# Twelve row maxima of tile 2 taken among the second half's query products, POOL's rounding of the output weights in four, and the expert stage in another order

### Which function is being tuned?

```python
x = hidden_states                                             # (1, 1024, 512)
x = x + layernorm(memory_attention(layernorm(x)))             # elu(q)+1, retrieved = num/den, then Wo
x = x + layernorm(gated_ffn(layernorm(x)))                    # RMS norm, silu(g)*u, 1792 wide
x = x + layernorm(attention(layernorm(x)))
x = x + layernorm(experts(layernorm(x)))

def attention(h):                     # 32 query heads of 16, one key and value head
    qkv = h @ Wqkv
    scores = einsum("bqhd,bkd->bhqk", q, k) * 16 ** -0.5
    scores = where(pos_k <= pos_q, scores + slopes * (pos_k - pos_q), -1e30)
    probs = softmax(scores)
    return einsum("bhqk,bkd->bqhd", probs, v).reshape(B, S, H) @ Wo

def experts(x):                       # 28 experts of rank 8, the best two of each token
    base = x @ base_W.T
    logits = x @ gate_W.T
    top_vals, top_idx = top_k(logits, 2)
    gate_full = zeros(N, 28).at[rows, top_idx].add(softmax(top_vals))
    h = einsum("nd,erd->ner", x, lora_A) * (gate_full * 2.0)[:, :, None]
    return base + einsum("ner,eor->no", h, lora_B)
```

### What does the change do?

Twelve of tile 2's 32 pieces of row maxima are taken among the query products of the second half: six behind the third chunk, six behind the fourth, there with tile 1's shift transposition three pieces before the end. The key's low part of the second half is taken before the query chunk's low part instead of behind it. POOL rounds the output weights in four pieces of one 128-row block each, and those who wait for them wait for four. In the expert stage, the transposition of the gated values moves from the odd slot to the even slot of the next tile, between L3 and O3; the adapter product, the statistics, the scale and the delta each come one tile earlier; POOL takes the add of one tile before the scale of the next; DVE takes the last tile's add; the gates are cut in two with the low part of the previous tile's transposed values between; and there are two slots fewer.

```diff
--- before.py
+++ after.py
@@ -62,6 +62,7 @@
 VW = 32
 S1_BUFS, S2_BUFS, P_BUFS = 3, 3, 12
 LEAD, DELAY = 3, 3
+EARLY_THIRD = 12
 
 NE, RANK, SCALING = 28, 8, 2.0
 ER = NE * RANK
@@ -140,8 +141,11 @@
 
     first = [(0, n) for n in range(len(score_pieces(0)) + 1)]
     second = [(1, n) for n in range(len(score_pieces(1)))]
-    return [first[0:4] + second[0:2], first[4:6] + second[2:6], first[6:8] + second[6:10] + first[8:],
-            second[10:]]
+    third = [(2, n) for n in range(len(score_pieces(2)))]
+    return [first[0:4] + second[0:2], first[4:6] + second[2:6],
+            first[6:8] + second[6:10] + first[8:] + third[0:EARLY_THIRD // 2],
+            second[10:] + third[EARLY_THIRD // 2:EARLY_THIRD - DELAY] + [(1, len(second))]
+            + third[EARLY_THIRD - DELAY:EARLY_THIRD]]
 
 
 def row_maxima_order():
@@ -151,7 +155,8 @@
 
 
     order = sum(early_maxima_order(), [])
-    for t in range(2, NT):
+    order += [(2, n) for n in range(EARLY_THIRD, len(score_pieces(2)))]
+    for t in range(3, NT):
         items = [(t, n) for n in range(len(score_pieces(t)))]
         order += items[:DELAY] + [(t - 1, len(score_pieces(t - 1)))] + items[DELAY:]
     order.append((NT - 1, len(score_pieces(NT - 1))))
@@ -172,7 +177,7 @@
 
     slots = [[t, kb, p, None, None, None] for t in range(NT) for p in range(2) for kb in range(t + 1)]
     scores = len(slots)
-    for e in range(2 * (NT + 3)):
+    for e in range(2 * (NT + 2)):
         slots.append([None, None, None, None, None, e])
     for slot in slots:
         slot[3] = [[] for g in range(4)]
@@ -577,7 +582,7 @@
             for t in range(2, NT):
                 shift_rows_in(t)
                 if t == 2:
-                    sp.wait_ge(wo1_ready, 1)
+                    sp.wait_ge(wo1_ready, KC)
                     sp.wait_ge(v_turned, 2)
                     for k in range(2):
                         sp.dma_start(we_raw[:, k, :], A["we"][k]).then_inc(we_in[k], 16)
@@ -838,9 +843,9 @@
             pre_lo(2, 7)
             q_low(3)
             for f in range(CHUNKS):
-                q_low(CHUNKS + f)
                 if f == 1:
                     k_low(1)
+                q_low(CHUNKS + f)
                 early_maxima(f)
 
 
@@ -877,6 +882,8 @@
                 dve.tensor_tensor(prob[:, t, 0:1], top[:, t, 1:2], top[:, t, 0:1], ALU.subtract).then_inc(gap_ready, 1)
                 link(dve.max_index(topi[:, t, :], top[:, t, :], l))
                 link(dve.tensor_copy(top[:, t, 0:2], topi[:, t, 0:2]))
+
+            def gates_on(t):
                 dve.wait_ge(gap_exp, t + 1)
                 pr = prob[:, t, :]
 
@@ -904,11 +911,18 @@
                 if e % 2 == 0:
                     if i < NT:
                         gates(i)
-                else:
-                    if 3 <= i:
-                        post_stats(3, i - 3, O3[(i - 3) % 4])
                     if 1 <= i <= NT:
                         h_low(i - 1)
+                    if i < NT:
+                        gates_on(i)
+                else:
+                    if 1 <= i <= NT:
+                        post_stats(3, i - 1, O3[(i - 1) % 4])
+                    if i == NT + 1:
+                        dve.wait_ge(x_ready[3], NT - 1)
+                        dve.wait_ge(delta_ready[3], NT)
+                        dve.tensor_tensor(x[:, NT - 1, :], x[:, NT - 1, :], delta_of(3, NT - 1), ALU.add)\
+                           .then_inc(x_ready[3], 1)
 
             for t, kb, p, after, steps_back, e in slots:
                 for g in range(4):
@@ -1110,18 +1124,17 @@
             def experts(e):
                 i = e // 2
                 if e % 2 == 0:
-                    if i < NT:
-                        act.wait_ge(gap_ready, i + 1)
-                        act.activation(prob[:, i, 1:2], prob[:, i, 0:1], ACT.Exp).then_inc(gap_exp, 1)
-                else:
                     if 1 <= i <= NT:
                         t = i - 1
                         act.wait_ge(ht_done, t + 1)
                         if t >= 2:
                             act.wait_ge(y_done[3], t - 1)
                         split_hi(ht_hi[:, t % 2], HT[0:ER // 2, :].rearrange("p (c n) -> p c n", c=2), ht_hi_ready)
-                    if 3 <= i:
-                        post_apply(3, i - 3, O3[(i - 3) % 4])
+                    if i < NT:
+                        act.wait_ge(gap_ready, i + 1)
+                        act.activation(prob[:, i, 1:2], prob[:, i, 0:1], ACT.Exp).then_inc(gap_exp, 1)
+                elif 2 <= i:
+                    post_apply(3, i - 2, O3[(i - 2) % 4])
 
             batch = 0
             for t, kb, p, after, steps_back, e in slots:
@@ -1264,9 +1277,10 @@
             pool.wait_ge(q_done, 2 * CHUNKS)
             for f in range(CHUNKS):
                 pool.wait_ge(q_in[f], 48)
-            pool.tensor_copy(wo1_hi[:], wo1_raw[:]).then_inc(wo1_hi_ready, 1)
-            pool.wait_ge(wo1_hi_ready, 1)
-            pool.tensor_tensor(wo1_lo[:], wo1_raw[:], f32(wo1_hi[:]), ALU.subtract).then_inc(wo1_ready, 1)
+            for k in range(KC):
+                pool.tensor_copy(wo1_hi[:, k], wo1_raw[:, k]).then_inc(wo1_hi_ready, 1)
+                pool.wait_ge(wo1_hi_ready, k + 1)
+                pool.tensor_tensor(wo1_lo[:, k], wo1_raw[:, k], f32(wo1_hi[:, k]), ALU.subtract).then_inc(wo1_ready, 1)
 
             def expert_weights(k):
                 pool.wait_ge(we_in[k % 2], 16 + 16 * (k // 2 + 1))
@@ -1299,9 +1313,12 @@
                             pre_scale(3, u)
                             if u == 6:
                                 adapter_weights(1)
-                if e is not None and e % 2 and e // 2 >= 3:
-                    post_scale(3, e // 2 - 3)
-                    add(3, e // 2 - 3)
+                if e is not None and e % 2:
+                    i = e // 2
+                    if 2 <= i <= NT:
+                        add(3, i - 2)
+                    if 1 <= i <= NT:
+                        post_scale(3, i - 1)
 
 
         @block.tensor
@@ -1596,7 +1613,7 @@
                     if k == 0:
                         pe.wait_ge(bg_a_read, t + 1)
                         if t == 0:
-                            pe.wait_ge(wo1_ready, 1)
+                            pe.wait_ge(wo1_ready, KC)
                     ins = product(BG, at_hi[:, k], at_lo[:, k], wo1_hi[:, k], wo1_lo[:, k], k == 0, k == KC - 1)
                     if k == KC - 1:
                         ins.then_inc(y_done[2], 1)
@@ -1606,24 +1623,33 @@
                     pre_turn(3, t)
 
             def experts(e):
-                i = e // 2
-                if e % 2 == 0 and i < NT:
-                    pe.wait_ge(nt_ready[3], i + 1)
-                    hi, lo = tile_transpose(3, i)
-                    if i == 0:
-                        pe.wait_ge(we_ready, KC)
-                    if i >= 2:
-                        pe.wait_ge(hs_ready, i - 1)
-                    for k in range(KC):
-                        ins = product(L3[i % 2], hi[:, k], lo[:, k], we_hi[:, k, HID:], we_lo[:, k, HID:],
-                                      k == 0, k == KC - 1)
-                    ins.then_inc(l3_done, 1)
-                    if i >= 4:
-                        pe.wait_ge(delta_ready[3], i - 3)
-                    for k in range(KC):
-                        product(O3[i % 4], hi[:, k], lo[:, k], we_hi[:, k, 0:HID], we_lo[:, k, 0:HID], k == 0, False)
-                if e % 2 and 2 <= i < NT + 2:
-                    t = i - 2
+                i, t = e // 2, e // 2 - 1
+                if e % 2 == 0:
+                    if i < NT:
+                        pe.wait_ge(nt_ready[3], i + 1)
+                        hi, lo = tile_transpose(3, i)
+                        if i == 0:
+                            pe.wait_ge(we_ready, KC)
+                        if i >= 2:
+                            pe.wait_ge(hs_ready, i - 1)
+                        for k in range(KC):
+                            ins = product(L3[i % 2], hi[:, k], lo[:, k], we_hi[:, k, HID:], we_lo[:, k, HID:],
+                                          k == 0, k == KC - 1)
+                        ins.then_inc(l3_done, 1)
+                    if 0 <= t < NT:
+                        pe.wait_ge(hs_ready, t + 1)
+                        if t:
+                            pe.wait_ge(ht_ready, t)
+                        for c in range(2):
+                            ins = turn(HT[0:ER // 2, c * P:(c + 1) * P],
+                                       hs[:, t % 2, c * (ER // 2):(c + 1) * (ER // 2)])
+                        ins.then_inc(ht_done, 1)
+                    if i < NT:
+                        if i >= 4:
+                            pe.wait_ge(delta_ready[3], i - 3)
+                        for k in range(KC):
+                            product(O3[i % 4], hi[:, k], lo[:, k], we_hi[:, k, 0:HID], we_lo[:, k, 0:HID], k == 0, False)
+                elif 0 <= t < NT:
                     pe.wait_ge(ht_ready, t + 1)
```

(8 more changed lines are left out.)

### What did one profiled run look like?

The page is one execution under the profiler, slowest core; times in us unless marked ns, Lnnn a source line. Parts: engine busy times, 40 slices in busy tenths (PEclk is TensorE's granted clock), DMA queues, the critical chain, the costliest instruction groups (busy, mean ns, idle before and its releaser), DMA issues.

```text
span 787.3 us, 9699 instructions
## 1 busy us (share of the span) xinstructions
PE 747.1 (95%) x3570; PEld 516.8 (66%) x3570; DVE 452.2 (57%) x1016; ACT 360.8 (46%) x606; POOL 265.2 (34%) x210
## 2 busy tenths in 40 slices
PE   6999998999999999999988999999999999999894
PEld 4568887888888888788775455555555454445773
DVE  5778765421121326313668888778887886254654
ACT  3535556333343433332412355555565656784112
POOL 2755556643467755432403001202102012030224
PEclk9999999999999999999998999999999999999998
DMA  8821001432223232210981920001000000000011
GB/s 331 357 81 41 1 1 40 165 140 104 81 86 116 87 114 81 80 41 4 158 114 23 127 57 3 1 3 52 2 1 2 3 0 14 1 1 1 1 40 67
DMA packets 15988, 51.55 MB, mean 65 GB/s; under 512 B 2435, under 2 KB 3331, under 8 KB 14534
## 3 DMA queue, kind: packets, MB, share of 16 engines
q1 hardware_dynamic: 15942, 50.95, 23.1%
HBM read 41.11 MB, written 2.10 MB: 55 GB/s over the span
## 4 chain that ended last, share of the span: by engine, by line
PE 83%; DVE 10%; ACT 2%; POOL 2%; issue 2%; DMA 0%; POOLq 0%; SPq 0%; DVEq 0%
PE psum L1311 10%; PE psum L1312 9%; PE psum L1313 9%; PE psum L1557 8%; PE psum L1471 8%; PE psum L1569 8%; PE psum L1342 7%; PE psum L1344 6%; PE psum L1343 6%; PE psum L1316 4%; DVE rowmax L795 2%; DVE psum L791 2%; PE psum L1560 2%; PE psum L1480 1%; PE psum L1482 1%
## 5 line engine op out<-in xcount | busy, mean ns | idle before, releaser
L1136 ACT ACTIVATE probs<-psum 128x512 f32<-128x512 f32 x288 | 160.9, 603 | 100.0 <-PE psum L1557 60.8
L1155 POOL TENSOR_TENSOR rstd<-ve,mhalf 128x1 f32<-128x1 f32 x64 | 37.5, 585 | 346.7 <-DVE ve L617 338.2
L1471 PE MATMUL psum<-kt,qt 112*128 112x512 f32 (+3 forms) x384 | 131.4, 400 | 5.7 <-DVE rowmax L795 3.9
L795 DVE TENSOR_REDUCE rowmax<-psum 128x1 f32<-128x512 f32 (+2 forms) x176 | 113.2, 685 | 20.2 <-PE psum L1471 11.0
L1190 POOL TENSOR_TENSOR wf_lo<-wf_raw,wf_hi 128x1536 fp32r<-128x1536 f32 x28 | 98.1, 3503 | 74.4 <-ACT wf_hi L928 74.3
L1557 PE MATMUL psum<-qt,kt 112*128 112x512 f32 x288 | 120.8, 441 | 0.4 <-ACT probs L1136 0.4
L1557 PEld LDWEIGHTS psum<-qt,kt 112*128 112x128 f32 x288 | 53.8, 191 | 61.3 <-ACT probs L1136 49.1
L689 DVE TENSOR_TENSOR hid<-silu,psum 128x512 f32<-128x512 f32 x28 | 19.2, 687 | 127.3 <-PE psum L1344 116.3
L1471 PEld LDWEIGHTS psum<-kt,qt 112*128 112x128 f32 x384 | 70.7, 195 | 32.1 <-DVE rowmax L791 12.5
L791 DVE CUSTOM_DVE_ANT_0 psum<-psum,late 128x512 f32<-128x512 f32 (+1 forms) x128 | 77.6, 647 | 19.3 <-PE psum L1471 18.5
L1342 PE MATMUL psum<-mt_hi,wf_hi 128*128 128x512 f32 x224 | 87.6, 391 | 0.3 <-PE psum L1313 0.3
(11 more groups left out here) (157 smaller groups left out, 1303.5 us busy)
## 6 DMA issues: line engine op xcount, KB each, us to landing
wf_raw<-in_wf SPq DMA_DIRECT2D x28, 768.0 KB, 4.3
wo_raw<-in_wo SPq DMA_DIRECT2D x9, 1024.0 KB, 11.3
x<-in_x SPq DMA_DIRECT2D x8, 256.0 KB, 10.2
wq_raw<-in_wq SPq DMA_DIRECT2D x8, 256.0 KB, 4.7
qt<-qh SPq DMA_DIRECT2D x8, 256.0 KB, 11.3
qt<-mt_hi SPq DMA_DIRECT2D x8, 256.0 KB, 11.7
out<-x SPq DMA_DIRECT2D x8, 256.0 KB, 2.0
we_raw<-in_we SPq DMA_DIRECT2D x4, 382.0 KB, 5.2
```

What stands on the lines that cost most here:

```text
L795: dve.tensor_reduce(rowmax[:, b, part, q, j:j + nh], s1_bank(use)[:, 0:nh * kw].rearrange("p (h k) -> p h k", h=nh), X, ALU.max)\
L1136: act.activation(probs[:, use % P_BUFS, :], s2_bank(use), ACT.Exp).then_inc(p_ready, 1)
L1471: ins = pe.matmul(dst[:, i * kw:(i + 1) * kw], qt[0:STK, j + i, cols(t)], kt[:, q, k0:k0 + kw], start=(i == 0), stop=not diagonal, skip_gr ...
```

### How fast was the old version?

| | before |
|---|---|
| time, median of 3 runs | 790.31 us (789.39 to 791.58) |
| the profiled execution: its time | 789.94 us |
| its span in the trace | 787.3 us |
| PE busy | 747.1 us (95%) |
| DVE busy | 452.2 us (57%) |
| ACT busy | 360.8 us (46%) |
| POOL busy | 265.2 us (34%) |
| chain that ended last, by engine | PE 83%, DVE 10%, ACT 2%, POOL 2%, issue 2% |

### Faster or slower?

The kernel now needs 1.5% less time.

The kernel after the change takes 778.15 us (median of 4 runs, 776.8 to 780.28), against 790.63 us for the kernel before (789.39 to 791.58). The ratio is 0.9845, with a 95% interval of 0.9819 to 0.9872. The profiled execution took 778.07 us; its span is 776.2 us, 11.1 us less than the 787.3 us before.

What follows compares the result with a forecast made beforehand. The prediction took the last stage's end as bound by a drain, not TensorE's sum, and the second half's stretch by DVE maxima. 790.3 - 8.5 (stage) - 0.5 (key's low part) = 781.3 us, between 777.5 and 785.5.

Steps and rivals of the forecast that it cites:

- The stage's gain: Last stage: two to three passes and most delta waits go, against about 2 us of new serial end; 8.5 us taken.
- The drain: Last stage's end, set by norm passes of about 3.04 us per tile; two to three go, 6.1 to 9.1 us.
- POOL's order: Last stage: POOL takes each tile's add ahead of the next tile's scale, so a tile costs about 3.04 us.
- TensorE's waits for delta: Last stage: deltas that free O3 come a slot earlier, so most of TensorE's 3.7 us of waits goes.
- The new serial end of tile 7: Last stage: turn, rounding, low part and adapter of tile 7 run serially, costing about 2 us.
- The early maxima: Second half's products: twelve DVE pieces add 6 us before the first exponentials and leave a later DVE-bound stretch; even.
- The key's low part first: Second half: key's low parts (1.41 us, on the chain) go before the query's, running in a gap; 0.5 to 1.4 us.
- The rounding in four: POOL's rounding of the output weights in four pieces has much slack; gain nothing.
- The other way: Early pieces cost 6 us unreturned, DVE's last-stage order stalls TensorE about 0.8 us per tile; 792.5 us, slower 0.04.

### Why was the prediction right?

The forecast was 781.3 us, and 778.15 us was measured: the direction and the range held, and the gain was underestimated (9.0 us forecast, 12.5 us between the medians, 11.1 us between the two traces). The main cause is the place of the norm in the expert stage. Before, a tile's statistics came one slot pair behind its adapter product, so the deltas that free the four base-product banks came late. TensorE waited 3.7 us for them, and behind its last product a backlog of norms was left on POOL. With only the norm moved into the adapter product's slot, the stage shrank from 69.6 to 61.8 us (1.6 us of it the clock, see below); with the whole new order it is 58.5 us. That the sum came out so near is partly luck. The forecast put 6.1 to 9.1 us behind TensorE's last product, where 3.0 us were, and on TensorE's side at most 3.7 us of waits less 2 us for a new serial end, where 8.1 us were: one term too large covered for another that was too small.

- **The stage's gain, forecast 8.5 us.** It is 11.1 us in the pair of traces. 1.6 us of this are a clock at half speed, which the traced execution of the kernel before shows near 747 us and which was absent in one of the kernel with the attention's edits alone, where the old expert stage had the same waits (68.0 us for the stage); 9.5 us remain. Both effects that the forecast named, the drain and the deltas that free the banks, are there; their sizes were the other way round.
- **The drain (the norms left to POOL behind TensorE's last product), forecast as two to three passes of 3.04 us, 6.1 to 9.1 us.** This term was too large. Behind the last adapter product stood 9.2 us before (778.1 to 787.3 us) and stand 6.2 us now (770.0 to 776.2 us): 3.0 us less. The forecast read the row of POOL passes from 771.55 us on as following TensorE's work, but TensorE worked on until 778.1 us, so most of those passes were hidden behind it. The 3.0 us are POOL's lateness, since the last statistics began at 778.17 us and their scale at 781.74 us, 3.57 us later, for 1.18 us now; and the last add, 0.69 us on DVE for 1.26 us on POOL.
- **POOL's order.** The forecast blamed that POOL takes a tile's add before the next tile's scale. This order is the same in both kernels; only the statistics reach POOL earlier, so that the queue is empty when the last ones come.
- **TensorE's waits for delta, 3.7 us, forecast as mostly gone.** TensorE's side was the larger part, and larger than these waits: TensorE's last product ends 8.1 us earlier, or 6.5 us without the clock. The waits for delta went from 3.7 us to nothing, the one for tile 7's rounded attention output from 1.2 us to nothing (an adapter product fills it now), and those for the transposed values' low part from 1.9 to 1.3 us: 5.5 us. The trace counts a wait from the modelled end of a matmul, and the first product behind a wait takes 0.34 us to the next start where 0.23 us is usual, so the 1.0 us that is left is of the size of such refills; these were not measured by themselves.
- **The new serial end of tile 7 (its values are turned, rounded and split before the last adapter product), forecast at 2 us.** It is a wait of 1.3 us, and it replaces two of 0.9 us each. So it cost nothing. Most of it is not the splitting: DVE first takes the statistics of the tile before (766.87 to 767.97 us), and only then the low part that TensorE waits for.
- **The early maxima, forecast as even.** In this pair of traces it is even at the end, but by another way. They cost 3.0 us up to the first output copy (the key's low part's gain included), not 6, and by the third copy they had paid back 4.4 us. The cost varies (the first copy starts at 437.4 to 438.5 us in the three traces without them and at 440.4 to 443.3 us in the three with them), the gain hardly: the second copy follows the first by 5.1 us in all three with them, by 8.6 to 8.9 us without. Then TensorE waited 1.3 us for tile 2's shift rows, which lay 12 us behind the second half's query loads; the loads start later now (433.25 us for 429.73 us), because in the queue they follow tile 1's shift rows. With two of the four query chunks loaded earlier, that wait was gone and the last output copy came 1.05 us earlier (716.63 for 717.68 us, one trace each). The attention's edits alone measured a ratio of 0.9971 (0.9942 to 1.0), so whether they gain a little is open.
- **The key's low part first, forecast at 0.5 to 1.4 us.** It ran in a gap, as said: 401.25 us for 403.91 us, and the maxima behind it began at 404.29 us for 405.36 us. From the start of the maxima ahead of it to those behind it takes 6.7 us in the three traces with this order and 8.2 to 8.6 us in the three without, so it saved about 1.5 us there. What of that is left at the end can't be told from the maxima's share.
- **The rounding in four, forecast at nothing.** It wasn't tried alone; no wait for the output weights is in the traces.

The other way, to 792.5 us, would have needed the cut gates to stall TensorE; from 742 to 752 us it is busy all the time. It also needed the stretch that the early maxima leave to be at a low clock and to give nothing back. The clock was low there, 0.76 to 0.83 granted from 437 to 447 us in the three traces without the early maxima, but with them it is 0.96 to 1.00, and the stretch gave back 4.4 us.

What the remaining 3.3 us of the reorder consist of was not taken apart by a run. They are the difference between the norm moved alone (61.8 us) and the whole new order (58.5 us). The two traces place them: TensorE's last product ends 2.7 us earlier (52.4 us behind the last output copy for 55.1), with a wait of 1.3 us for a low part and one of 1.2 us for tile 7's attention output gone, and the last add on DVE saves 0.6 us.

### What carries over to other kernels?

Where banks are reused in turn, the step that frees a bank belongs in the slot in which its data is complete: here one slot pair of delay in the norms, which run on other engines, cost 6.2 us of a stage of 68.0 us. Don't size a drain by the chain of the last engine alone; look when the engine ahead of it ends, for passes that lie beside its work are not the end's price. Work that is moved forward is paid back only if the data that the following step needs also arrives earlier, so look at what its loads queue behind.

### What did the runs show of the hardware?

Small transfers wait for large ones that the same queue issued before them: rows of 8 KB took 12.0 to 13.0 us to land when 3 MB of query loads had been issued from 433.25 to 441.3 us ahead of them, and 1.9 us, the median of all such transfers, when half of those loads had been issued some 15 us earlier. The Trainium skill ("DMA: Bandwidth & Descriptors", Queues, rings and completion order) says that each DMA engine consumes descriptors in ring order; these two traces agree.

The same waits of TensorE, 1.83 and 1.84 us long, were followed by a fall to 1.2 GHz in the traced execution of the kernel before (0.66 granted from 747 to 752 us, products 0.43 us apart for 0.23 us) and by none in that of the kernel with the attention's edits alone (1.00 granted). Such a wait so cost 1.6 us more in one, and nothing in the other; what decided it is open.
